# The first group's maxima in two parts: six pieces before the first slots, twelve after them

**Trace summary.** The page is one execution under the profiler, slowest core; times in us unless marked ns, Lnnn a source line. Parts: engine busy times, 40 slices in busy tenths (PEclk is TensorE's granted clock), DMA queues, the critical chain, the costliest instruction groups (busy, mean ns, idle before and its releaser), DMA issues.

```text
span 2220.6 us, 47734 instructions
## 1 busy us (share of the span) xinstructions
PE 1962.5 (88%) x17942; PEld 1037.0 (47%) x17942; DVE 1637.6 (74%) x4442; ACT 1087.7 (49%) x1417; POOL 840.8 (38%) x827
## 2 busy tenths in 40 slices
PE   4678889889999989988998999899998988999995
PEld 2222334334344444444443444343433477788773
DVE  5887888767887787878876877787787376655575
ACT  1456545544555455545554555455554545444431
POOL 3011143233323432343233323333233447876653
PEclk9688979999999999999998999999999999999997
DMA  3245310201111111120111021112110456787696
GB/s 124 77 158 177 124 54 26 58 21 40 49 35 45 52 37 39 41 73 16 49 41 63 16 66 28 59 25 61 37 40 16 158 98 110 131 165 126 157 281 192
DMA packets 109663, 175.67 MB, mean 79 GB/s; under 512 B 14576, under 2 KB 80376, under 8 KB 108288
## 3 DMA queue, kind: packets, MB, share of 16 engines
q1 hardware_dynamic: 82560, 136.24, 20.5%
q0 software_dynamic: 26592, 36.00, 8.8%
q10 hardware_dynamic: 288, 0.39, 0.1%
HBM read 76.43 MB, written 70.44 MB: 66 GB/s over the span
## 4 chain that ended last, share of the span: by engine, by line
PE 56%; DVE 28%; ACT 5%; issue 4%; DMA 3%; POOL 2%; SPq 1%; another core or an unknown queue 1%; ACTq 0%; POOLq 0%; DVEq 0%
PE bank L1829 11%; PE bank L1881 8%; DVE bank L1277 8%; DVE max_part L1271 7%; PE bank L1861 6%; PE bank L1792 5%; PE misc L1815 4%; PE bank L1768 4%; PE pv L1815 3%; PE bank L1742 3%; PE bank L1872 3%; ACT arena L1074 2%; PE bank L1908 2%; PE bank L1730 1%; DVE max_part L1277 1%
## 5 line engine op out<-in xcount | busy, mean ns | idle before, releaser
L1074 ACT ACTIVATE arena<-bank 128x1024 f32<-128x1024 f32 (+1 forms) x640 | 593.5, 936 | 439.2 <-PE bank L1792 412.6
L1277 DVE CUSTOM_DVE_ANT_0 bank<-bank,mask 128x512 f32<-128x512 f32 (+3 forms) x1024 | 472.3, 521 | 70.5 <-PE bank L1768 59.9
L888 POOL TENSOR_SCALAR_AFFINE_SELECT arena<-arena 128x512 f32<-128x512 f32 x256 | 170.8, 674 | 669.8 <-ACT arena L1074 668.8
L1829 PE MATMUL bank<-feat_parts,ffn_sb 128*128 128x512 f16 x1536 | 371.4, 391 | 10.9 <-DVE max_part L1277 6.7
L1271 DVE TENSOR_REDUCE max_part<-bank 128x2 f32<-128x1024 f32 x256 | 312.4, 1220 | 25.2 <-PE bank L1768 23.0
L1792 PE MATMUL bank<-arena 50*128 50x256 f16 (+1 forms) x2560 | 245.0, 271 | 75.8 <-DVE max_part L1271 22.3
L1768 PE MATMUL bank<-arena 48*128 48x512 f16 (+3 forms) x1536 | 234.1, 350 | 60.9 <-DVE max_part L1277 20.3
L951 POOL DMA_INDIRECT sum<-arena,feat x142 | 232.3, 1636 | 140.2 <-DVE arena L1503 70.1
L957 POOL TENSOR_TENSOR hidden<-silu_h,hidden 128x512 f16<-128x512 f32 x128 | 155.9, 1221 | 235.1 <-ACT hidden L1107 234.2
L1815 PE MATMUL misc<-arena,v_sb 128*32 128x256 f32 (+1 forms) x3072 | 238.0, 383 | 1.3 <-POOL arena L888 1.3
L1829 PEld LDWEIGHTS bank<-feat_parts,ffn_sb 128*128 128x128 f16 x1536 | 142.4, 100 | 203.5 <-issue 37.4
(11 more groups left out here) (217 smaller groups left out, 2487.5 us busy)
## 6 DMA issues: line engine op xcount, KB each, us to landing
arena<-parts SPq DMA_DIRECT2D x378, 64.0 KB, 2.3
feat<-lists SPq DMA_DIRECT2D x71, 265.0 KB
sum<-feat_parts SPq DMA_DIRECT2D x9, 1024.0 KB, 6.4
rows<-x SPq DMA_DIRECT2D x8, 1024.0 KB, 5.5
x_sb<-x SPq DMA_DIRECT2D x16, 512.0 KB, 6.5
sum<-norm SPq DMA_DIRECT2D x14, 512.0 KB, 3.3
ffn_parts<-hidden SPq DMA_DIRECT2D x8, 768.0 KB, 4.2
arena<-ffn_parts SPq DMA_DIRECT2D x8, 768.0 KB, 6.3
```

What stands on the lines that cost most here:

```text
L888: gp.affine_select(p, p, [[0, GH], [1, P]], ALU.is_ge, 0.0, 0, -1).then_inc(masked, 1)
L1074: sc.activation(to[:, :, lo:QC], of[:, :, lo:QC], ACT.Exp, scale=SCALE / QK_SCALE ** 2).then_inc(exp_done, 1)
L1277: last = vec.tensor_tensor_reduce(scored, scored, mask[:, 512 - nk:], scale=1.0, scalar=NEG, op0=ALU.add, op1=ALU.max, accum_out=max_part[ ...
L1829: last = mm(to[:, 512 * m:512 * m + 512], w_up[s][W_PART[i]][:, f, m * RH + h * P:m * RH + (h + 1) * P], feat_parts[:, A_PART[i], f, c * 5 ...
```

**Timings so far.**

| | before |
|---|---|
| median of three runs | 2225.18 us |
| profiled execution, its own time | 2222.34 us |
| its span in the trace | 2220.6 us |
| TensorE matmul (PE) busy | 1962.5 us, 88% |
| VectorE (DVE) busy | 1637.6 us, 74% |
| ScalarE (ACT) busy | 1087.7 us, 49% |
| GpSimd (POOL) busy | 840.8 us, 38% |
| mean granted TensorE clock | 0.952 of full speed |

**Computes.**

```python
h = _layernorm(x, axis=-1) * (1 + ca) + sa
q, k, v = heads(h @ w_qkv)
scores = einsum('...hqd,...hkd->...hqk', q, k) / np.sqrt(d_model)
attn = softmax(where(causal, scores, -1e30), axis=-1)
x = x + ga * (einsum('...hqk,...hkd->...qhd', attn, v) @ w_o)
h = _layernorm(x, axis=-1) * (1 + cb) + sb
x = x + gb * (shared(h) + routed(h))
```

**Patch.** The maxima of the first group of the first batch are taken in another order: first the six pieces that belong to the first 512 queries (three for each pair), then the other twelve. Twelve of the eighteen pieces stay in `start`; the shift of the first 512 queries is computed after the sixth, and its transposes, copy and transfers follow by themselves. The last six pieces stand in slots 0 to 2, the shift of the other 512 queries in slot 3 and its transposes in slot 4. The scores of slot 0 wait for the first half of the shift, those of slot 6 (the first that read queries from 512 on) for the second. In group 0 of this batch the 18 pieces of the next group move from slots 0 to 13 to slots 3 to 13, and five weight shares and the modulation matmuls of the first batch move to later slots. `SEG` and the columns in `MAX_CHUNKS` are renumbered so that the early tiles lie together. On the first group the three shift instructions of VectorE become six for each half.

```diff
@@ -54,21 +54,28 @@
-SEG = {0: 0, 2: 1, 1: 2, 5: 3, 6: 4, 4: 5, 3: 6, 7: 7}
+SEG = {3: 0, 0: 1, 2: 2, 1: 3, 5: 4, 6: 5, 4: 6, 7: 7}
 MAX_CHUNKS = (
-    (((3, 0, 512, 0),), 24),
+    (((3, 0, 512, 0),), 0),
     (((7, 0, 512, 0),), 28),
     (((7, 512, 512, 0),), 29),
-    (((5, 0, 512, 0),), 14),
-    (((0, 0, 128, 0), (2, 0, 384, 128)), 3),
-    (((6, 0, 512, 0),), 16),
-    (((1, 0, 256, 0), (5, 512, 256, 256)), 10),
-    (((4, 0, 512, 0),), 21),
-    (((6, 512, 384, 0), (4, 512, 128, 384)), 17),
+    (((5, 0, 512, 0),), 18),
+    (((0, 0, 128, 0), (2, 0, 384, 128)), 7),
+    (((6, 0, 512, 0),), 20),
+    (((1, 0, 256, 0), (5, 512, 256, 256)), 14),
+    (((4, 0, 512, 0),), 25),
+    (((6, 512, 384, 0), (4, 512, 128, 384)), 21),
 )
 NCH = len(MAX_CHUNKS)
 MASKED = [i for i, (pieces, _) in enumerate(MAX_CHUNKS) if any(k0 + nk == (qt + 1) * P for qt, k0, nk, _ in pieces)]
+
+EARLY_CHUNKS = [n for n, (pieces, _) in enumerate(MAX_CHUNKS) if pieces[0][0] < NT // 2]
+PIECES = [(i, n) for i in range(PAIRS) for n in range(NCH)]
+PIECES_FIRST = sorted(PIECES, key=lambda x: (x[1] not in EARLY_CHUNKS, x[0]))
 MAXES = PAIRS * NCH
+MAXES_EARLY = PAIRS * len(EARLY_CHUNKS)
+
+MAXES_START = 12
...
@@ -152,7 +159,9 @@
 UNITS_OF_W = NS + NE
 FIRST = (
-    (15, "mods"), (19, "guards"), (21, "gates_out"), (4, "share", 0), (6, "share", 1), (7, "share", 2), (15, "share", 3), (22, "share", 4),
+    (0, "max_rest", 12), (0, "max_rest", 13), (1, "max_rest", 14), (1, "max_rest", 15), (2, "max_rest", 16), (2, "max_rest", 17),
+    (3, "shifts_rest", 0), (4, "turn_rest", 0),
+    (18, "mods"), (19, "guards"), (21, "gates_out"), (13, "share", 0), (15, "share", 1), (18, "share", 2), (21, "share", 3), (25, "share", 4),
     (29, "share", 5), (46, "share", 6), (48, "share", 7), (57, "share", 8), (66, "share", 9), (68, "share", 10), (70, "share", 11), (19, "load_x1"),
     (24, "spread1", 0), (35, "spread1", 1), (37, "norm1"), (40, "turn", 0), (48, "turn", 1), (51, "qk", 0), (57, "qk", 1), (67, "v", 0), (68, "v", 1),
     (7, "qk", 2), (24, "qk", 3), (72, "load_x", 0), (59, "load_gates"), (9, "zero", 0), (25, "zero", 1), (44, "zero", 2), (74, "zero", 3),
...
@@ -262,8 +271,10 @@
         g = (w + 1) % NG
         s = t % GROUP
         maxes = []
-        if s < MAX_SLOTS and (g or head):
-            maxes = [("max", g, p) for p in range(MAXES * s // MAX_SLOTS, MAXES * (s + 1) // MAX_SLOTS)]
+
+        late = 3 if v == "first" and w == 0 else 0
+        if late <= s < MAX_SLOTS and (g or head):
+            maxes = [("max", g, p) for p in range(MAXES * (s - late) // (MAX_SLOTS - late), MAXES * (s - late + 1) // (MAX_SLOTS - late))]
         readers = ("rest", "place", "low", "lengths")
         out += [e for e in extra if e[0] in readers]
...
@@ -322,19 +333,22 @@
 WORK["start"] = [("turn", 0), ("turn", 1), ("qk", 0), ("qk", 1), ("v", 0), ("v", 1)]
-WORK["start"] += [("max", 0, p) for p in range(MAXES)] + [("max_turn", 0)]
+WORK["start"] += [("max", 0, p) for p in range(MAXES_EARLY + 2)] + [("turn_early", 0)]
+WORK["start"] += [("max", 0, p) for p in range(MAXES_EARLY + 2, MAXES_START)]
+
...
@@ -669,11 +684,14 @@
                         sp.dma_start(q_stack[to, g, :, :], parts[of:of + HD * PAIRS, g % 2, Q_PART[i], :]).then_inc(stacked[g], 16)
                         sp.dma_start(k_stack[to, g, :, :], parts[64 + of:64 + of + HD * PAIRS, g % 2, K_PART[i], :]).then_inc(stacked[g], 16)
-            def shift(b, g):
+            def place_shifts(g, n, done):
+                for s in range(2):
+                    sp.dma_start(q_stack[ROW_HALF * s + KS:ROW_HALF * s + KS + SHIFT, g, :, n],
+                                 shift_rows[SHIFT * PAIRS * s:SHIFT * PAIRS * (s + 1), n]).then_inc(done, 16)
+
+            def shift(b, g, n=slice(0, T)):
                 sp.wait_ge(rows_ready, at_group(b, g))
-                for s in range(2):
-                    sp.dma_start(q_stack[ROW_HALF * s + KS:ROW_HALF * s + KS + SHIFT, g, :, :],
-                                 shift_rows[SHIFT * PAIRS * s:SHIFT * PAIRS * (s + 1), :]).then_inc(shift_in, 16)
+                place_shifts(g, n, shift_in)
             def list_rows(row, n=ROWS):
                 return list_dram[bass.ds(row, n), :].rearrange("(t p) d -> p t d", p=P)
...
@@ -844,7 +864,8 @@
             stack(0, 0, (0,))
             stack(0, 1)
-            shift(0, 0)
+            sp.wait_ge(early_rows, 1)
+            place_shifts(0, slice(0, T // 2), early_in)
             batch(0, "first")
             batch(1, "second")
             for b in range(2, B - 1):
...
@@ -1144,6 +1167,9 @@
                         exps(b, v, at[0])
                     elif kind == "raw":
                         raw_copy(b, at[0])
+                    elif kind == "turn_rest":
+                        act.wait_ge(max_turned, 1)
+                        sc.activation(shift_rows[:, T // 2:T], buffer_b(v, (kind, 0))[0:SHIFT * GH, T // 2:T], ACT.Copy).then_inc(rows_ready, 1)
                     elif kind == "max_turn":
                         shift_copy(b if at[0] else b + 1, v, at[0])
                     elif kind == "ot":
...
@@ -1190,7 +1216,8 @@
                 sc.dma_start(q_stack[to, 0, :, :], parts[of:of + HD * PAIRS, 0, Q_PART[i], :]).then_inc(stacked[0], 16)
                 sc.dma_start(k_stack[to, 0, :, :], parts[64 + of:64 + of + HD * PAIRS, 0, K_PART[i], :]).then_inc(stacked[0], 16)
             part_hi(0, "start", 1)
-            shift_copy(0, "start", 0)
+            act.wait_ge(early_turned, 1)
+            sc.activation(shift_rows[:, 0:T // 2], buffer_b("start", ("turn_early", 0))[0:SHIFT * GH, 0:T // 2], ACT.Copy).then_inc(early_rows, 1)
             batch(0, "first")
             batch(1, "second")
             for b in range(2, B - 1):
...
@@ -1263,11 +1290,11 @@
                     vec.tensor_scalar(v_last[:, t, :].rearrange("p t (h d) -> p t h d", d=HD), of[:, :, n:, :], 1.0 / W_SCALE, None, ALU.mult).then_inc(v_ready, 1)
             def maxima(b, v, g, p):
-                pieces, col = MAX_CHUNKS[p % NCH]
-                i = p // NCH
+                i, n = (PIECES_FIRST if (b, g) == (0, 0) else PIECES)[p]
+                pieces, col = MAX_CHUNKS[n]
                 dve.wait_ge(max_full, at_max(b, g, p))
-                of = buffer_of(v, ("max", g, p))[:, :].rearrange("p (s n) -> p s n", s=2)
-                if p % NCH not in MASKED:
+                of = buffer_of(v, ("max_rest", p) if v == "first" and (b, g) == (0, 0) else ("max", g, p))[:, :].rearrange("p (s n) -> p s n", s=2)
+                if n not in MASKED:
                     vec.tensor_reduce(max_part[:, :, i, col:col + 1].rearrange("p s n -> p (s n)"), of, AX.X, ALU.max).then_inc(max_read, 1)
                     return
...
@@ -1278,16 +1305,28 @@
                                                         accum_out=max_part[:, s, i, to:to + 1])
                 last.then_inc(max_read, 1)
-            def shifts(b, g, base):
+            def shifts_of(t, base):
+
+                if t == ALL_SEG:
+                    m = max_row[:, :, :, :].rearrange("p s i t -> p (s i t)")
+                    chain(vec.tensor_reduce(m, max_part[:, :, :, :].rearrange("p s i (t k) -> p (s i t) k", k=4), AX.X, ALU.max), base)
+                    high, low = (max_bf[:, :, a, :, :] for a in range(SHIFT))
+                    chain(vec.tensor_scalar(high, max_row[:, :, :, :], -1.0 / SHIFT_UNIT, None, ALU.mult), base)
+                    return vec.scalar_tensor_tensor(low, max_row[:, :, :, :], -1.0 / SHIFT_UNIT, high, ALU.mult, ALU.subtract)
+                for s in range(2):
+                    chain(vec.tensor_reduce(max_row[:, s, :, t], max_part[:, s, :, 4 * t.start:4 * t.stop].rearrange("p i (t k) -> p i t k", k=4),
+                                            AX.X, ALU.max), base)
+                    high, low = (max_bf[:, s, a, :, t] for a in range(SHIFT))
+                    chain(vec.tensor_scalar(high, max_row[:, s, :, t], -1.0 / SHIFT_UNIT, None, ALU.mult), base)
+                    last = vec.scalar_tensor_tensor(low, max_row[:, s, :, t], -1.0 / SHIFT_UNIT, high, ALU.mult, ALU.subtract)
+                return last
+
+            def shifts(b, g, base, t=ALL_SEG):
                 dve.wait_ge(max_read, at_max(b, g, MAXES - 1))
                 if past(at_group(b, g - 1)):
                     dve.wait_ge(max_turned, at_group(b, g - 1))
-                m = max_row[:, :, :, :].rearrange("p s i t -> p (s i t)")
-                chain(vec.tensor_reduce(m, max_part[:, :, :, :].rearrange("p s i (t k) -> p (s i t) k", k=4), AX.X, ALU.max), base)
-                parts_of = [max_bf[:, :, a, :, :] for a in range(SHIFT)]
-                chain(vec.tensor_scalar(parts_of[0], max_row[:, :, :, :], -1.0 / SHIFT_UNIT, None, ALU.mult), base)
-                vec.scalar_tensor_tensor(parts_of[1], max_row[:, :, :, :], -1.0 / SHIFT_UNIT, parts_of[0], ALU.mult, ALU.subtract).then_inc(max_ready, 1)
+                shifts_of(t, base).then_inc(max_ready, 1)
```

(70 more changed lines are left out.)

**Predicted.** The prediction took VectorE, not TensorE, to bound the kernel at the start. Idle time won, extra instructions and moved shares summed as 6.1 - 1.8 + 1.5 = 5.8 us gained, giving 2219.5 us, range 2213 to 2225 us.

**Outcome.** Change in run time: +0.39%.

| | before | after |
|---|---|---|
| median, same chip | 2221.22 us (42 runs) | 2228.69 us (42 runs) |
| ratio to before | | 1.0039 (95%: 1.0028 to 1.0049) |
| profiled execution, its own time | 2222.34 us | 2224.89 us |
| its span | 2220.6 us | 2223.1 us |
| VectorE busy | 1637.6 us | 1639.7 us |

The changed kernel is slower by 0.39%, 8.7 us by the ratio. The two profiled executions are only 2.6 us apart. Runs of one kernel lie up to 23 us apart, so the size of the effect is taken from the ratio, and a trace shows where waits lie.

What follows compares the result with a forecast made beforehand.

Steps and rivals of the forecast that it cites:

- What is won is VectorE's idle time of 6.1 us, and everything behind shifts by it: Ahead of the first scores: VectorE's 6.1 us idle time is filled with maximum pieces, and all later work starts earlier.
- The moved shares and matmuls find free room behind slot 13 and give 1 to 2 us: Slots behind 13: VectorE had 3 us free in 20, so work moved there may give 1 to 2 us more.
- The extra small instructions, 1.5 to 2 us: First group's shift: six small instructions for each half instead of three in all, costing some 1.5 to 2 us more.
- The other side: Strongest way to be wrong: two places lose 4 us each, giving 2228 us; a slower kernel had a chance of 0.07.
- the second half's chain up to slot 6: From slot 3 to the scores of slot 6: takes its 4.8 us with little beside it, 4 us lost.
- the matmuls and shares packed on the next group's maxima: Slots 13 to 25: the moved work meets the maxima of the next group, 4 us lost.

**Why the prediction was wrong.**

**The outcome and its causes.** The kernel became 8.7 us slower where 5.8 us less were forecast. Two parts of the change lose, each by itself. One is the modulation matmuls (TensorE's work for the gates of the layer) moved from slot 15 to slot 18, right ahead of their only reader, the guards (some 7.6 us of small VectorE instructions in slot 19): with nothing else changed the kernel before took 1.0027 times as long (1.0011 to 1.0043), 6 us. The other is the split of the first group's maxima: with it kept and the whole table of extra work (those matmuls and the weight shares, which turn feed-forward weights to half precision) as before, the kernel took 1.0024 (1.0005 to 1.0043), 5 us. The intervals are too wide to say whether the two together are less than their sum.

**"What is won is VectorE's idle time of 6.1 us, and everything behind shifts by it": the step that failed.** Of the 6.1 us, 4.9 were filled. But the gain was counted as if VectorE would never be idle again because it had work left. Work left in its program is not work it can start: a piece of the maxima must first be scored by TensorE into one of three buffers, in TensorE's own order. At slot 6 TensorE waited 0.85 us for the second half of the shift and then had scores, values and transposes to make; at slot 7 it had the projection, 3.5 us. VectorE idled for 2.4 us and 2.8 us in those two places, where the kernel before had kept it busy. From 48.3 us, where the first group's maxima begin, to the start of slot 40 its idle time came to 17.6 us, and to 17.0 us with the split alone, against 14.1 and 12.8 us in two traces of the kernel before. That VectorE had lived on a queue of scored pieces there, which the filled gap took away, is a reading of these traces and not shown by itself. The second wait can also come from the moved weight shares (it was 1.8 us with the shares moved and nothing else), but with the split and the shares in their old slots it was 2.8 us as well.

With all eighteen pieces kept ahead of slot 0, only the chain of the first half (shift, transposes, copy, transfers) made early and the table as before, the idle time was 9.9 us and the ratio 0.9986 (0.9968 to 1.0005), against 1.0024 with six of the pieces beside slots 0 to 2. So the early chain is not what loses. What loses is among the three things that differ between these two kernels: six pieces beside the first slots, the next group's eighteen pressed into eleven slots instead of fourteen, and the second half's chain three slots later. They weren't separated, and neither was the granted clock, which from slot 8 to 16 was 0.82 in the first of the two and 0.63 in the other.

**"The moved shares and matmuls find free room behind slot 13 and give 1 to 2 us": wrong in sign.** The room was read from a stretch (100 to 120 us) that begins ahead of slot 16: VectorE was idle for 2.5 us in slots 8 to 15 and for only 0.8 us in slots 16 to 23. The five shares moved alone changed nothing (1.0003, 0.9987 to 1.0019). The sum took the modulation matmuls for another item of free size, but their reader stayed in slot 19: ending at 117.91 us they hold the guards back to 117.95 us instead of 114.96 us, and the guards' 7.6 us then lie on the first pieces of the next group. One wait tells it in every trace: TensorE's wait for the third of those pieces was 4.9 to 5.3 us in all four kernels with the matmuls in slot 18 (the changed one, the table alone, the split with the shares back, the matmuls alone) and 1.5 us in the four traces with the table as before. In the two kernels with the matmuls in slot 15 and the shares late, that piece did not wait, but the scores around it did, up to 2.4 us.

**The extra small instructions, 1.5 to 2 us: right.** The two halves of the shift took 56.62 to 57.63 us and 74.85 to 76.38 us, 2.5 us against 0.7 before.

**The other side.** The prediction named both places as the way to be wrong: the second half's chain up to slot 6, and the matmuls and shares packed on the next group's maxima, at 4 us each and a time of 2228 us, with 7% for a slower kernel. That the measured median was 2228.69 us is luck. The 2228 us started from 2225.18 us, the median of three runs, and stood for under 3 us more; against the 42 runs of before the kernel lost 8.7 us, so that the loss against the forecast was 14.5 us and not 8. The second chain itself was short (VectorE was done at 76.38 us, the scores ran at 80.13 us); its direct wait was 0.85 us and not 4. Asking which instruction reads the moved matmuls, and in which slot it stands, would have put this case first.

**What stays open.** With the matmuls put back to slot 15 in the split kernel (one share in slot 20), slot 40 started 5.8 us earlier in the trace, but the timed ratio was 1.0029 (1.0006 to 1.0051), whose interval overlaps that of the whole change, 1.0039 (1.0028 to 1.0049). So in the timed runs the cost of the moved matmuls is shown for the unsplit kernel alone. Nor was it measured by itself what the longer stretches at half granted clock cost.

**What to carry to other kernels.**

An engine's idle time ahead of a pipeline is only won if the engine doesn't wait longer inside it; look at who feeds it, in what order and through how many buffers, before shifting the end by the gap. Move a producer only together with its reader: a matmul put one slot ahead of the instruction that reads it made the reader wait here, and all behind it in that engine's order with it. When an edit has two parts, time each on the old kernel; here both lost, and a version with neither the moved table nor pieces beside the first slots was no slower than before.

**What the runs showed of the hardware.**

Some small VectorE instructions took longer when they started while a mask of GpSimd ran. In the changed kernel L1320, an instruction of the second half's shift, took 0.58 us (at 75.56 us; the mask ran from 75.48 to 76.12 us) and 0.17 us just before it:

```profile
75.06 0.17 DVE L1320 TENSOR_SCALAR max_bf<-max_row 128x8 f16<-128x8 f32 x1
...
75.48 0.64 POOL L909 TENSOR_SCALAR_AFFINE_SELECT arena<-arena 128x512 f32<-128x512 f32 x1 [6.83 <-ACT arena L1097]
75.56 0.58 DVE L1320 TENSOR_SCALAR max_bf<-max_row 128x8 f16<-128x8 f32 x1
```

It ended 0.02 us behind the mask. The Trainium skill, page "SBUF — State Buffer", section "SBUF: two separate sides", says that VectorE in some modes and GpSimd take one port pair as an exclusive lock for a whole instruction, and that the one that starts second is blocked. These rows agree with that, with 0.4 us lost; in which mode VectorE ran L1320 they do not show. Some of the guards' instructions are lengthened in the same way, in before (L1366 at 119.02 us, 0.61 us) as in after (L1399 at 121.15 us, 0.60 us instead of 0.28); L1402 at 120.04 us, which started ahead of its mask, took its usual 0.28 us.

TensorE's granted clock rose and fell at other places in the two kernels. In before it was half (1.2 GHz) until 95.2 us, rose while the projection of slot 7 ran (91.5 to 96.1 us), and the stretch from slot 8 to 16 had 0.90. In after it rose at 87.3 us in the same projection, fell again at 94.1 us after TensorE had waited 2.46 us for VectorE (to 92.81 us), and the stretch from slot 8 to 16 had 0.71. The time of the same instructions shows the two levels: four scores matmuls take 0.61 us at half and 0.39 us at full clock. That the wait made the clock fall is not shown, and how much of the 8.7 us the half clock is was not measured by itself.
